# The end of the last graph layer, moved into the walk over its edges

**Profile.** The page is one execution under the profiler, slowest core; times in us unless marked ns, Lnnn a source line. Parts: engine busy times, 40 slices in busy tenths (PEclk is TensorE's granted clock), DMA queues, the critical chain, the costliest instruction groups (busy, mean ns, idle before and its releaser), DMA issues. The chain is left out here.

```text
span 10434.0 us, 118292 instructions
## 1 busy us (share of the span) xinstructions
PE 4947.7 (47%) x25243; PEld 4584.6 (44%) x25244; DVE 4078.6 (39%) x6298; ACT 1648.5 (16%) x4570; POOL 7579.6 (73%) x7979
## 2 busy tenths in 40 slices
PE   4455466544445664444455543333333144444442
PEld 4444455544445554444444443333333144444442
DVE  4555522322222443222223322222222666666666
ACT  0111111000000110000000211111111144444443
POOL 7777777777777777777777547777777467777776
PEclk7676677766666776666677755565666666676666
DMA  4222222222222222222222135555555332222222
GB/s 95 53 54 54 58 62 64 56 53 53 53 53 56 63 64 52 53 53 53 53 54 54 42 94 132 132 132 132 132 133 126 82 52 54 54 54 54 54 54 50
DMA packets 814746, 736.19 MB, mean 71 GB/s; under 512 B 384195, under 2 KB 661626, under 8 KB 814106
## 3 DMA queue, kind: packets, MB, share of 16 engines
q0 software_dynamic: 254016, 522.34, 20.7%
q1 hardware_dynamic: 492336, 167.80, 7.0%
q10 hardware_dynamic: 68176, 43.12, 1.3%
HBM read 595.62 MB, written 137.01 MB: 70 GB/s over the span
## 5 line engine op out<-in xcount | busy, mean ns | idle before, releaser
L562 PE MATMUL ps<-ring,onehot 128*128 x18880 | 3664.0, 375 | 3846.0 <-SPq L335 2738.6
L562 PEld LDWEIGHTS ps<-ring,onehot 128*128 128x128 f32 x18880 | 3450.9, 283 | 4042.9 <-issue 4042.7
L471 POOL DMA_INDIRECT ring<-z_rows,idx_ring x1568 | 1479.8, 944 | 661.1 <-issue 477.7
L471 POOL DMA_INDIRECT ring<-wh_rows,idx_ring x1568 | 1481.0, 945 | 597.1 <-issue 473.5
L471 POOL DMA_INDIRECT ring<-h_rows,idx_ring x1568 | 1479.9, 944 | 495.9 <-issue 477.5
L471 POOL DMA_INDIRECT ring<-x_rows,idx_ring x1568 | 1479.9, 944 | 495.3 <-issue 477.5
L471 POOL DMA_INDIRECT ring<-in_x,idx_ring x1568 | 1486.1, 948 | 478.8 <-issue 475.9
L1103 DVE SCALAR_TENSOR_TENSOR onehot<-key,first_node,ps 128x1024 f32<-128x1024 f32 x1180 | 1508.5, 1279 | 729.1 <-issue 702.7
L1115 DVE TENSOR_TENSOR acc<-acc,ps 128x129 f32 x1180 | 337.4, 286 | 3218.6 <-PE ps L562 3208.7
L1508 DVE TENSOR_TENSOR_SCAN work<-onehot,work,ps 128x1024 f32<-128x1024 bf16 x195 | 457.7, 2347 | 1455.2 <-PE ps L565 1455.2
L565 PE MATMUL ps<-ident,ring 128*128 128x128 f32 x1568 | 385.9, 428 | 1208.8 <-SPq L335 1208.8
(11 more groups left out here) (182 smaller groups left out, 3179.1 us busy)
## 6 DMA issues: line engine op xcount, KB each, us to landing
max_rows<-ring SPq DMA_DIRECT2D x392, 256.0 KB, 4.0
onehot<-starts_dram SPq DMA_DIRECT2D x196, 256.0 KB, 3.7
ring<-in_x,idx_ring POOLq DMA_INDIRECT x1568
ring<-h_rows,idx_ring POOLq DMA_INDIRECT x1568
ring<-x_rows,idx_ring POOLq DMA_INDIRECT x1568
ring<-z_rows,idx_ring POOLq DMA_INDIRECT x1568
ring<-wh_rows,idx_ring POOLq DMA_INDIRECT x1568
idx_ring<-in_src SPq DMA_DIRECT2D x784, 4.0 KB
```

The lines of the kernel that those rows point to most:

```text
L471: pool.indirect_dma_start(ring[:, r * J + j, 0:cols], None, table[q], bass.IndirectOffsetOnAxis(idx_ring[:, r, j:j + 1], 0)).then_inc(gath ...
L562: return nc.tensor.matmul(o, lhsT, rhs, start=start, stop=stop)
```

**Old kernel.**

- median of 3 runs: 10438.07 us (10437.44 to 10439.24)
- profiled execution, own time: 10435.81 us
- its span: 10434.0 us
- granted TensorE clock, mean: 0.668
- busy share PE / DVE / ACT / POOL: 47% / 39% / 16% / 73%

**Computes.**

```python
Wh = h @ W                                             # 12500 x 128
score = Wh[row] @ a_src + Wh[col] @ a_dst              # one number per edge
edge_e = jnp.exp(-jax.nn.leaky_relu(score, negative_slope=0.2))
e_rowsum = jax.ops.segment_sum(edge_e, row, num_segments=n)
h_prime = jax.ops.segment_sum(edge_e[:, None] * Wh[col], row, num_segments=n)
h_prime = h_prime / e_rowsum[:, None]
x = _layernorm(x + jax.nn.elu(h_prime), axis=-1)       # (x - mean) / sqrt(var + 1e-5)
```

**Patch.** The walk's last 98 steps carry one block each of what followed the walk. VectorE takes the reciprocal of one block's sum, and at every second step elu, residual and statistics of a pair of blocks; ScalarE takes the mean, the exponential and the normalization of one block a step; roots are taken and outputs stored from ScalarE's queue for fourteen blocks at a time. The last seven blocks are normalized by VectorE and stored by SyncE. GpSimd only gathers. The part of the walk that is written out grows, and the loops shrink to GAT_LOOP turns.

```diff
-HALF = LOTS // 2
-DVE_LOTS = 4
+GAT_LOOP = (CHUNKS - 2) // 6
+BATCH = 2 * LOT
+BATCHES = BLOCKS // BATCH
+DVE_LAST = LOT
 CONSTS = 15 + X_PARTS
...
-            def store_lots(first, n, sem, before):
...
-            store_lots(0, HALF, "pool_normed", 0)
-            store_lots(HALF, DVE_LOTS, "normed", BLOCKS)
-            store_lots(HALF + DVE_LOTS, HALF - DVE_LOTS - 1, "pool_normed", HALF)
-            sp.wait_ge(S["pool_normed"], LOTS - DVE_LOTS)
-            b0 = (LOTS - 1) * LOT
+            sp.wait_ge(S["normed"], BLOCKS + DVE_LAST)
+            b0 = BLOCKS - DVE_LAST
             sp.dma_start(out[b0 * P:full * P, :].rearrange("(b p) f -> p b f", p=P),
                          X[:, b0:full, :]).then_inc(S["out_stored"], 16)
             sp.dma_start(out[full * P:N_NODES, :], X[0:N_NODES - full * P, full, :]).then_inc(S["out_stored"], 16)
-            sp.wait_ge(S["out_stored"], 16 * (LOTS + 1))
+            sp.wait_ge(S["out_stored"], 16 * (BATCHES + 2))
...
-            def gat_mean(m):
...
-                norm_lot(m, m - DVE_LOTS)
...
-            with act.Fori(0, BLOCKS // 2 - 1) as i:
+            with act.Fori(0, GAT_LOOP) as i:
                 chain.enter(i, 6)
                 for n in range(1, 7):
                     weigh(6 * i + n, n)
                     lay_p(6 * i + (n + 2), n + 2)
-                chain.leave(BLOCKS // 2 - 1)
-            for k in range(STEPS - 6, STEPS):
+                chain.leave(GAT_LOOP)
+            def mean_of(b):
+                pair = b // 2
+                act.wait_ge(S["inv_ready"], BLOCKS + b + 1)
+                if b % 2 == 0 and pair >= 2:
+                    act.wait_ge(S["pair_out"], pair - 1)
+                chain.up(nc.scalar.mul(h_pair[:, pair % 2, b % 2 * D:(b % 2 + 1) * D], acc[:, b, 0:D], inv[:, b:b + 1]))
+            def exp_pair(pair):
+                chain.done()
+                chain.link(nc.scalar.activation(e_pair, h_pair[:, pair % 2, :], ACT.Relu, scale=-1.0))
+                if pair:
+                    act.wait_ge(S["pair_out"], pair)
+                nc.scalar.activation(elu_ps, e_pair, ACT.Exp, scale=-1.0).then_inc(S["e_ready"], 1)
+            def norm_block(b):
+                if b % BATCH == 0:
+                    act.wait_ge(S["scales_ready"], b // BATCH + 1)
+                nc.scalar.activation(X[:, b, :], X[:, b, :], ACT.Identity, bias=mv[:, b, 1:2], scale=rstd[:, b:b + 1]
+                                     ).then_inc(S["act_normed"], 1)
+            def store_out(first, end):
+                act.wait_ge(S["act_normed"], end)
+                act.dma_start(out[first * P:end * P, :].rearrange("(b p) f -> p b f", p=P), X[:, first:end, :]
+                              ).then_inc(S["out_stored"], 16)
+            def last_third(k):
+                b = k - CHUNKS - 1
+                if b < 0:
+                    return
+                mean_of(b)
+                if b % 2:
+                    exp_pair(b // 2)
+                if b > BATCH:
+                    norm_block(b - BATCH - 1)
+                if b and b % BATCH == 0:
+                    root(rstd[:, batch(b // BATCH - 1)])
+                    if b > BATCH:
+                        store_out(b - 2 * BATCH, b - BATCH)
+            for k in range(6 * GAT_LOOP + 1, STEPS):
                 weigh(k, k)
                 if k < STEPS - 2:
                     lay_p(k + 2, k + 2)
-            def exp_lot(m, n):
...
+                last_third(k)
+            at = BLOCKS - BATCH
+            norm_block(at - 1)
+            store_out(at - BATCH, at)
+            root(rstd[:, batch(BATCHES - 1)])
+            for b in range(at, BLOCKS - DVE_LAST):
+                norm_block(b)
+            store_out(at, BLOCKS - DVE_LAST)
...
+                def run(ks, offset, after=None):
                     cs = {ks[0] - 2: chunk_of(1, offset + ks[0] - 2), ks[0] - 1: chunk_of(1, offset + ks[0] - 1),
                           ks[0]: chunk_of(1, offset + ks[0])}
                     for k in ks:
                         cs[k + 1] = step(offset + k, k, cs[k], k != ks[-1], cs[k - 2])
+                        if after:
+                            after(k)
                 dve.wait_ge(S["p_out"], 16)
                 c = step(0, 0, chunk_of(1, 0), True)
                 dve.wait_ge(S["cols_out"], 16)
                 step(1, 1, c, False)
-                with dve.Fori(0, (STEPS - 7) // 6) as i:
+                with dve.Fori(0, GAT_LOOP) as i:
                     chain.enter(i, 6 * 4)
                     run(range(2, 8), 6 * i)
-                    chain.leave((STEPS - 7) // 6)
-                run(range(6 * ((STEPS - 7) // 6) + 2, STEPS), 0)
-                add_step(GAT, STEPS - 2, (STEPS - 2) % 3)
-                add_step(GAT, STEPS - 1, (STEPS - 1) % 3)
-                dve.wait_ge(S["acc_done"], 4 * (STEPS + 1))
+                    chain.leave(GAT_LOOP)
+                run(range(6 * GAT_LOOP + 2, STEPS), 0, gat_last_third)
+            def block_scale(b):
+                dve.wait_ge(S["acc_done"], WALKS_BEFORE[GAT] * (STEPS + 1) + CHUNKS + 1 + b)
+                total = acc[:, b, D:D + 1]
+                if b == BLOCKS - 1:
+                    link(v.scalar_tensor_tensor(out=total, in0=part_f[:, :], scalar=float(N_NODES % P), in1=total,
+                                                op0=ALU.is_ge, op1=ALU.add))
+                v.reciprocal(inv[:, b:b + 1], total).then_inc(S["inv_ready"], 1)
+            def pair_out(pair):
+                at = slice(2 * pair, 2 * pair + 2)
+                dve.wait_ge(S["e_ready"], pair + 1)
+                link(v.scalar_tensor_tensor(out=elu_ps, in0=h_pair[:, pair % 2, :], scalar=0.0, in1=elu_ps,
+                                            op0=ALU.max, op1=ALU.add))
+                xs = X[:, at, :].rearrange("p b f -> p (b f)")
+                v.scalar_tensor_tensor(out=xs, in0=elu_ps, scalar=-1.0, in1=xs, op0=ALU.add, op1=ALU.add
+                                       ).then_inc(S["pair_out"], 1)
+                dve.wait_ge(S["pair_out"], pair + 1)
+                for b in (2 * pair, 2 * pair + 1):
+                    up(v.bn_stats(lstat[:, b % 2, :], X[:, b, :]))
+                chain.done()
+                for b in (2 * pair, 2 * pair + 1):
+                    up(v.bn_aggr(mv[:, b, :], lstat[:, b % 2, :]))
+            def batch_var(i):
+                at = batch(i)
+                chain.done()
+                link(v.scalar_tensor_tensor(out=rstd[:, at], in0=inv[:, at], scalar=0.0, in1=mv[:, at, 1],
+                                            op0=ALU.mult, op1=ALU.add))
+                v.tensor_scalar(rstd[:, at], rstd[:, at], LN_EPS, None, ALU.add).then_inc(S["sqrt_in"], 1)
+                roots[0] += 1
+            def batch_scale(i):
+                at = batch(i)
+                dve.wait_ge(S["sqrt_out"], roots[0])
+                link(v.reciprocal(rstd[:, at], rstd[:, at]))
+                v.scalar_tensor_tensor(out=mv[:, at, 1], in0=mv[:, at, 0], scalar=-1.0, in1=rstd[:, at],
+                                       op0=ALU.mult, op1=ALU.mult).then_inc(S["scales_ready"], 1)
+            def gat_last_third(k):
+                b = k - CHUNKS - 1
+                if b < 0:
+                    return
+                block_scale(b)
+                if b and b % 2 == 0:
+                    pair_out(b // 2 - 1)
+                if b and b % BATCH == 0:
+                    batch_var(b // BATCH - 1)
+                if b > BATCH and b % BATCH == 1:
+                    batch_scale(b // BATCH - 1)
...
-            pad_at = acc[:, BLOCKS - 1, D:D + 1]
-            link(v.scalar_tensor_tensor(out=pad_at, in0=part_f[:, :], scalar=float(N_NODES % P), in1=pad_at,
-                                        op0=ALU.is_ge, op1=ALU.add))
-            link(v.reciprocal(inv[:, :], acc[:, 0:BLOCKS, D]))
-            dve.sem_inc(S["inverses_ready"], 1)
-            up(v.tensor_scalar(deg[:, :], inv[:, :], 0.0, None, ALU.mult))
-            def gat_out(m, n):
...
-                blocks = slice(at * LOT, (at + HALF) * LOT)
-                norm_scale(blocks)
-                link(v.tensor_tensor(rstd[:, blocks], rstd[:, blocks], deg[:, blocks], ALU.add))
-                dve.sem_inc(S["scales_ready"], 1)
-            norm_lots(HALF, DVE_LOTS)
+            pair_out(BLOCKS // 2 - 1)
+            batch_var(BATCHES - 1)
+            batch_scale(BATCHES - 1)
+            dve.wait_ge(S["scales_ready"], BATCHES)
+            for b in range(BLOCKS - DVE_LAST, BLOCKS):
+                v.tensor_scalar(X[:, b, :], X[:, b, :], rstd[:, b:b + 1], mv[:, b, 1:2], ALU.mult, ALU.add
+                                ).then_inc(S["normed"], 1)
```

More of the change, by code:

```diff
@@ L70 @@
 X_PARTS = LOTS // 2
-HALF = LOTS // 2
-DVE_LOTS = 4
+GAT_LOOP = (CHUNKS - 2) // 6
+BATCH = 2 * LOT
+BATCHES = BLOCKS // BATCH
+DVE_LAST = LOT
 CONSTS = 15 + X_PARTS
 assert SORT_ROWS * SORT_COLS == EDGES and 1 << SORT_BITS == P * SORT_COLS and CONSTS_STEP + 2 < CHUNKS
```

(14 more changed lines are left out.)

**After the run.** Run time went down by 1.0%.

The changed kernel takes 10330.67 us (median of 4 runs, 10321.93 to 10333.27) against 10437.76 us (4 runs, 10433.65 to 10439.24): a ratio of 0.9896, interval 0.9885 to 0.9908, 107 us less. Its profiled execution took 10321.93 us with a span of 10320.1 us.

A forecast was written before the change was run, and what follows sets the result against it. GpSimd's gathers were taken to pace the walk; after the last chunk at 10299.5 us, 23 us of work and a 10 us close gave 10333 us, with waits 10342; range 10331 to 10372 us, 8 times in 10.

The forecast's parts named there:

- Gathers keep the pace: In the walk, GpSimd's gathers need about 6.6 us a step, VectorE with the added work 6.2, so gathers set the time.
- VectorE's cost of a step: In the walk's last 98 steps, the added work costs VectorE 2.6 us a pair of blocks, 1.3 us a step.
- my terms: Behind the last gathered chunk: two steps of 6.2 us, then 4.5, 2, 1.5 and 2.5 us, together about 23 us.
- The close: At the program's end, the last store and what follows it take 10 us, as in the kernel before.
- Waits between VectorE and ScalarE: Margin of a few microseconds for the two engines' waits, lifting the forecast from 10333 to 10342 us.
- The strongest way to the other side: Mutual waits at each pair in the walk: steps of 7.8 us or more, about 10460 us; slower was given 0.03.
- The rival: GpSimd without arithmetic: Posed with the behind-the-walk run: gain mostly from new operations, that run staying below 10380 us; no chance given.

**Why the prediction was right in its mechanism and wrong in its size.**

**The main cause.** The end of the last layer now runs under the gathers of the walk. Those set the pace in both kernels (1906.4 and 1906.2 us for the same gathers), and VectorE had been idle for over a third of the time beside them (62% busy). From the end of the last gather to the end of the program it is 28.9 us in place of 137.0, and these 108 us are the gain (107 us measured). With the same new pieces run behind the walk, the kernel took 10484.5 us, 57 us more than the kernel before, which took 10427.5 us when measured beside it: place, not cheaper operations, made the gain.

**Gathers keep the pace: right.** I had one step per 6.6 us from the gathers and 6.2 us for VectorE with the new work. VectorE took 5.67 us. With five more statistics per pair in the walk, their results unused, 0.49 us more a step, GpSimd still kept its pace (no gather started later than 1.35 us after the one before it), and the time behind the last gather grew by 2.9 us only. With the product of one-hot and scores made twice, 1.26 us more and 6.93 us a step, GpSimd waited 22.2 us until places for gathered chunks came free, and gathers and end together grew by 33 us. The pace turns over between the two.

**VectorE's cost of a step: forecast too high.** I put 1.3 us a step on the new work; it was 0.79 (5.67 less 4.88). The two sums on a pair took 0.41 and 0.42 us, more than the 0.31 scaled down from 896 columns, but the gaps that I had allowed between them were hardly there: a pair adds 6.45 - 4.88 = 1.57 us. This moved little, as only the two steps behind the last chunk count: 11.3 us (score sums at 10294.45 and 10305.79 us) where I had 12.4. One thing was not in the sum: VectorE was still busy with the step before when the last chunk landed (its last bytes moved before 10293.0 us) and took it up some 1.5 us later. From there to the last normalization it was 21.7 us (10294.45 to 10316.1), where my terms gave 22.9: the two nearly cancel.

**The close: the step that failed.** I let "the last store and the close take as before", 10 us. They took 4.0 us. (The old close was 9.3 us: I had read it from 10423.7 us, the end of VectorE's last lot but one, and the last lot ended at 10424.7.) In the kernel before 2.27 MB were still to be written when the last normalization ended; in the changed one 0.9 MB, as the earlier lots had left during the walk. I had written that the stores run under the walk, and did not draw what follows for the close. With all stores of ScalarE's queue held back to the end, 5.9 MB were left, the close took 21.7 us, and the time from the last gather to the end was 46.2 us in place of 28.9: the bytes set it. Nor was the old close given by the size of the output: 1.35 of its 2.27 MB are three lots that GpSimd had normalized 3 to 13 us earlier, and SyncE, which issues in program order, held them behind VectorE's last lot.

**Waits between VectorE and ScalarE: not there.** I added about 5 us for them to the sum. In the walk VectorE waited for ScalarE's exponential at no pair; the one wait of 3.6 us is at the last pair, which the sum had already. These 5 us and the 6 us of the close are the 11 us between the forecast of 10342 us and the 10330.67 measured. The time fell 0.3 us under the range of 10331 to 10372 us. So small a distance is chance, as the runs spread from 10321.9 to 10333.3 us; the 11 us are not, as the trace has the shorter close and no waits.

**The strongest way to the other side** was that VectorE and ScalarE wait for each other at each pair of blocks, in program order. That is what happens when the same pieces run behind the walk (3.07 us a pair, 69.6 us of waits of VectorE for ScalarE). In the walk VectorE makes its next step, 4.9 us, between the reciprocal that it hands to ScalarE and its use of the pair's exponential. Near the end, where VectorE runs without waits for chunks, the exponential was ready at 10287.58 us and used at 10288.36: 0.8 us were to spare, and neither engine stops for the other's answer at a pair.

**The rival: GpSimd without arithmetic.** In the old tail VectorE's sum over seven blocks (L1596) took 1.09 us as long as GpSimd stood still beside it, and 2.3 to 2.5 us once it ran beside GpSimd's subtraction (L530), which itself took 2.61 us in place of 1.69. The instruction just before the sum, started together with the subtraction, kept its 1.08 us. The sum without and with GpSimd beside it, in the kernel before:

```profile
10361.33 1.09 DVE L1596 SCALAR_TENSOR_TENSOR X<-onehot,X 128x896 f32 x1 [0.17 <-DVE onehot L1594]
...
10365.78 2.61 POOL L530 TENSOR_TENSOR X<-X,mv 128x896 f32<-128x896 f32 x1
...
10367.00 2.34 DVE L1596 SCALAR_TENSOR_TENSOR X<-onehot,X 128x896 f32 x1 [0.15 <-DVE onehot L1594]
```

The Trainium skill (SBUF — State Buffer, "Who interferes with whom") says that a VectorE instruction with two SBUF inputs contends with a GpSimd instruction that reads SBUF. The trace of the kernel before agrees with that, 1.09 against 2.34 us. It can carry the smaller part of the gain: six lots took 6.85 us each where the ones before them took 5.0, and VectorE's own eight normalizing instructions took 17.1 us where one alone took 1.08. That makes about 20 us of 108, an estimate from these times. The old pieces of seven blocks, behind the walk and without GpSimd, were not tried, so what that alone would give stays open.

**What to carry to other kernels.**

When a loop is paced by one engine, work behind the loop that needs only finished pieces can be put into its last turns, up to the idle time the other engines have there; count that idle time as waits per turn, and leave a turn between producer and consumer so that they do not answer each other at once. What stays is what the last turn needs, so reckon it anew, the close included: the bytes still to be written when the last result is ready, over the rate of the closing stretch, and not the close of the old kernel. Look too at what an in-order queue holds back behind a lot that is not ready. A margin for waits should be tied to a wait that the order of the program makes necessary.

**What was not expected of the hardware.**

The closing stores ran at 224 to 271 GB/s in three kernels, whether 0.9 or 5.9 MB were left. Two ScalarE instructions on 128x128 tiles took different times: the mean, with a scale per partition, 392 ns, and the normalization, with bias and scale, 478 ns. They also differ in function, so that the second operand makes the difference is not shown.
